# First eight decay steps and first query rows spread by TensorE; the top-lists' turn moved ahead of the last two steps; two jobs in banks of their own

**Profiler page.** How to read it: one execution, slowest core, us unless ns; L and a number is a source line. 1 busy time by engine, 2 the same in 40 slices (tenths; PEclk the granted TensorE clock), 3 DMA queues, 4 the chain that set the end, 5 groups by cost and what they waited for, 6 DMA issues and landing times.

```text
span 836.9 us, 17482 instructions
## 1 busy us (share of the span) xinstructions
PE 783.8 (94%) x6460; PEld 678.3 (81%) x6460; DVE 541.6 (65%) x1024; ACT 508.7 (61%) x1184; POOL 413.8 (49%) x362
## 2 busy tenths in 40 slices
PE   7638999999999999999999999999999999999990
PEld 5526788888888888888888888888888888888880
DVE  6885756666566675666556675576556675565567
ACT  5695755766466665666466655665566655655455
POOL 7767636464255616463355626463364625471311
PEclk9778999999999999999999999999999999999995
DMA  8289898676567857676566757576667758670788
GB/s 279 93 284 226 302 372 214 171 197 196 150 155 192 178 178 165 160 196 193 162 148 193 187 167 161 165 195 190 177 145 189 192 165 230 167 179 16 219 254 288
DMA packets 137637, 160.85 MB, mean 192 GB/s; under 512 B 11856, under 2 KB 108624, under 8 KB 137552
## 3 DMA queue, kind: packets, MB, share of 16 engines
q1 hardware_dynamic: 124832, 142.91, 56.3%
q0 software_dynamic: 12288, 16.79, 12.5%
q10 hardware_dynamic: 432, 0.04, 0.0%
HBM read 117.48 MB, written 42.21 MB: 191 GB/s over the span
## 4 chain that ended last, share of the span: by engine, by line
PE 87%; DMA 3%; SPq 2%; POOL 1%; DVE 1%; issue 1%; ACT 1%; ACTq 0%; DVEq 0%; POOLq 0%
PE y_ps L1699 22%; PE g_ps L1666 21%; PE up_ps L1666 21%; PE m_ps L1542 5%; PE a_ps L1614 4%; PE o_ps L1650 3%; PE m_ps L1596 3%; PE m_ps L1560 2%; PE m_ps L1589 2%; DMA qk_dram<-qk_r 1%; PE o_ps L1639 1%; PE m_ps L1570 1%; SPq L739 1%; DMA ffn_dram<-y_sb,idx_all 1%; DMA w_raw<-w_experts 1%; SPq L695 1%
## 5 line engine op out<-in xcount | busy, mean ns | idle before, releaser
L1666 PE MATMUL up_ps<-xgt,w_r 128*128 128x512 f32 (+1 forms) x792 | 205.8, 395 | 0.0
L1699 PE MATMUL y_ps<-w_r,hid_r 128*128 128x256 f32 x1536 | 205.1, 282 | 0.7 <-DVE hid_r L1493 0.7
L1666 PE MATMUL g_ps<-xgt,w_r 128*128 128x512 f32 (+1 forms) x792 | 201.0, 389 | 3.3 <-ACT xgt L1046 1.8
L1699 PEld LDWEIGHTS y_ps<-w_r,hid_r 128*128 128x128 f32 x1536 | 192.5, 190 | 1.4 <-DVE hid_r L1493 1.0
L1467 DVE SCALAR_TENSOR_TENSOR sg<-sg,g_ps 128x512 f32<-128x512 f32 x123 | 84.2, 684 | 159.9 <-ACT sg L1211 159.9
L887 POOL TENSOR_TENSOR w_r<-w_raw,w_r 128x768 fp32r<-128x768 f32 x64 | 123.1, 1925 | 103.3 <-ACT w_r L1111 103.1
L1666 PEld LDWEIGHTS up_ps<-xgt,w_r 128*128 128x128 f32 x792 | 140.2, 188 | 26.8
L1666 PEld LDWEIGHTS g_ps<-xgt,w_r 128*128 128x128 f32 x792 | 137.7, 189 | 26.1 <-issue 3.6
L1211 ACT ACTIVATE sg<-g_ps 128x512 f32<-128x512 f32 (+1 forms) x132 | 77.1, 584 | 117.0 <-PE g_ps L1666 116.5
L916 POOL DMA_INDIRECT ffn_dram<-y_sb,idx_all x64 | 102.9, 1608 | 64.5 <-DVE y_sb L1369 49.0
L882 POOL TENSOR_SCALAR_AFFINE_SELECT lb_row<-lb_row 128x1024 f32<-128x1024 f32 x62 | 75.8, 1233 | 84.0 <-DMA lb_row<-lb_tiles 83.8
(11 more groups left out here) (246 smaller groups left out, 1021.2 us busy)
## 6 DMA issues: line engine op xcount, KB each, us to landing
lb_row<-lb_tiles SPq DMA_DIRECT2D x62, 512.0 KB, 4.5
w_raw<-w_experts SPq DMA_DIRECT2D x64, 384.0 KB, 3.7
qk_dram<-qk_r SPq DMA_DIRECT2D x32, 512.0 KB, 4.5
k_st<-qk_dram SPq DMA_DIRECT2D x96, 128.0 KB, 3.6
arena<-qk_dram SPq DMA_DIRECT2D x192, 64.0 KB, 3.0
x_all<-x SPq DMA_DIRECT2D x8, 512.0 KB, 9.7
xn_dram<-x_all SPq DMA_DIRECT2D x8, 512.0 KB, 6.6
e_row<-lb_tiles SPq DMA_DIRECT2D x64, 64.0 KB
```

The costliest lines, as they stand in the source:

```text
L1666: mm = pe.matmul(bank[:, 0:width(n)], w_r[:, m, a, at:at + P], xgt[:, b, k, tokens], start=(j == 0 and k == 0), stop=(j == len(passes) - 1 ...
L1699: mm = pe.matmul(y_ps[:, j, :], hid_r[p][:, a, (j - first_tile) * P:(j - first_tile + 1) * P], w_r[:, m, b, DOWN:DOWN + D], start=(m == 0 ...
```

**Timings so far.**

| What | Value |
|---|---|
| median of three runs | 839.39 us (839.04 to 839.81) |
| profiled execution | 838.68 us, span 836.9 us |
| TensorE busy over the span | 783.8 us (94%) |
| TensorE busy in 50 to 60 us | 2.80 us, granted clock 0.52 |
| TensorE busy in 60 to 70 us | 7.08 us, granted clock 0.63 |
| TensorE busy in 70 to 80 us | 7.29 us, granted clock 0.83 |
| TensorE busy in 90 to 100 us | 10.00 us, granted clock 1.00 |
| share of the DMA engines in 50 to 60 us | 1.00 |

**Task.**

```python
qc, kc, vc = map(to_chunks, (q, k, v))
lf = jnp.cumsum(log_f.reshape(b, nc, C, H).transpose(1, 0, 3, 2), axis=-1)
# in each chunk:
o_inter = jnp.einsum('bhid,bhde->bhie', qb * jnp.exp(lb)[..., None], S)
A = jnp.einsum('bhid,bhjd->bhij', qb, kb)
diff = jnp.where(mask, lb[..., :, None] - lb[..., None, :], -jnp.inf)
A = A * jnp.exp(diff)
...
affinity = jnp.transpose(jax.nn.softmax(logits, axis=-1), (0, 2, 1))
gating, idx = jax.lax.top_k(affinity, k)      # k = 128
x_in = x[bidx, idx]
h = silu(x_in @ w_gate) * (x_in @ w_up)
out = zeros.at[bidx, idx].add(gating[..., None] * (h @ w_down))
```

**Patch.** The first eight steps' logs no longer come back from DRAM. TensorE spreads them from the turned logs `lbt[0]` by a product with a broadcast identity column, over a product that puts -1e30 where the mask is shut. ScalarE reads them from PSUM. The query rows of batch 0 are spread in the same way. The four loads and masks of `lb` tiles and the eight loads of `e_row` for batch 0 are gone. Steps 0 to 5 are spread in the head; `top` stands in step 0, then come the spreads of steps 6 and 7 (in steps 0 and 1) and of the rows (in step 2). `kt` of chunk 0 moves from the head to step 1. `t` (1,1) and `kt` (0,2) get `up_ps` banks in place of `m_ps`. The batch-4 tokens are scaled by GpSimd in the head in place of ScalarE in step 2; the loads of weight blocks 2 and 3 are issued ahead of the loop in place of steps 6 and 7; `rows(0)` moves from step 7 to step 2, `weigh_queries` from 7 to 5, the split of `k` (1,0) from step 6 to 7.

```diff
+                def spread_logs(t):
+                    if t == 0:
+                        pe.wait_ge(soft, 6)
+                        pe.wait_ge(lb_turned, 2)
+                    if 2 <= t < FREE - 1:
+                        pe.wait_ge(e_done, t - 1)
+                    pe.matmul(first_logs(t)[:, :], one_r, shut_r.unsqueeze(1).broadcast_to([P, G4, P]), start=True, stop=False,
+                              skip_group_check=True)
+                    for j in range(G4):
+                        r = t * G4 + j
+                        mm = pe.matmul(first_logs(t)[:, j * P:(j + 1) * P], ident[:, r:r + 1].broadcast_to([P, P]),
+                                       lbt[0][:, 0, :], start=False, stop=True, skip_group_check=True)
+                    mm.then_inc(spread_done, 1)
+
+                def spread_rows(kk):
+                    if kk == 0:
+                        pe.wait_ge(m_read, len(FIRST))
+                    else:
+                        pe.wait_ge(lb_turned, 4)
+                    for c in range(TPB):
+                        r = c * H + kk * HH
+                        mm = pe.matmul(first_rows(kk)[:, c * P:(c + 1) * P], ones_wide[:, r * HD:r * HD + P], lbt[0][:, 0, :],
+                                       start=(c == 0), stop=True, skip_group_check=True)
+                    mm.then_inc(rows_spread, 1)
...
+                spread_logs(0)
+                spread_logs(1)
                 make(FIRST[4])
                 make(FIRST[5])
-                make(FIRST[6])
+                spread_logs(2)
+                spread_logs(3)
                 sums(1)
+                spread_logs(4)
+                spread_logs(5)
                 for u in range(LAST):
...
+                    if u < 2:
+                        spread_logs(6 + u)
+                    if u == 2:
+                        for kk in range(KD):
+                            spread_rows(kk)
...
-    SPECIAL = {("gate", 0): ("top", 0, 0), ("gate", 1): None, ("gate", 3): None, ("down", 4): ("t", 1, 1),
+    SPECIAL = {("gate", 0): ("top", 0, 0), ("gate", 1): ("kt", 0, 0), ("gate", 3): None, ("down", 4): ("t", 1, 1),
...
+            if job in (("kt", 0, 2), ("t", 1, 1)):
+                return up_ps[job[2] - 1 if job[0] == "t" else 1]
...
 SyncE, ahead of the loop:
-                sp.wait_ge(d_out, 16)
-                sp.wait_ge(chain[0], CHAIN)
-                for n in range(4):
-                    load_lb(n)
                 store_part(0, 2)
-                store_xn(2)
                 for n in range(2):
                     sp.wait_ge(qk_out[n], 16)
+                load_keys(0)
                 store_part(0, 3)
-                load_keys(0)
+                store_xn(2)
+                load_stacks(0)
                 store_xn(3)
-                load_stacks(0)
+                load_stacks(1)
                 store_lb(1)
-                load_stacks(1)
-                load_rows(0)
+                store_xn(4)
+                sp.wait_ge(d_out, 32)
+
+                sp.wait_ge(row_exp, 1)
                 for n in range(4, 6):
                     load_lb(n)
+                for n in range(2, 4):
+                    load_weights(n)
...
 GpSimd:
+                pool.wait_ge(soft, 2)
                 gates_sum(0)
                 gates_sum(1)
...
-                for n in range(FREE // 2):
-                    mask(n)
...
+                scaled(4)
...
 ScalarE, decays(t):
+                        logs = first_logs(t)[:, j * P:(j + 1) * P] if t < FREE else lb_of(t // 2)[:, h % HH, :]
+                        ins = act.activation(dec_of(t)[:, j, :], logs, ACT.Exp,
                                              bias=neg_lb[:, ch, h:h + 1])
```

More of the change, by code:

```diff
@@ L37 @@
 TOPK_ROUND = 8
+MASKED = -1e30
 def f32(ap):
@@ L117, in build @@
         consts, found, lists = (under[:, n, 1, :] for n in range(3))
+        first_tiles = (w_r[:, 1, 0, 0:P], w_r[:, 1, 0, P:2 * P], ahead[:, 0:TPB * H * HD])
         stat = (consts[:, 0:NT], consts[:, NT:2 * NT], consts[:, 2 * NT:4 * NT].rearrange("p (t n) -> p t n", n=2))
@@ L297, in normed @@
                     act.activation(xt0[:, HI, :, :], t_ps[i % 2][:, :, :], ACT.Copy).then_inc(kept_hi, 1)
+                one_r, shut_r, ones_wide = first_tiles
+                act.wait_ge(consts, 7)
+                act.activation(one_r, ident[:, :], ACT.Copy)
+                act.activation(shut_r, after[:, :], ACT.Copy, scale=MASKED)
+                act.activation(ones_wide.rearrange("p (r d) -> p r d", d=HD), spread(ident[:, 0:TPB * H], HD), ACT.Copy)
                 roots(0)
@@ L466, in mixed @@
     AHEAD = 8
-    XN_STORES = {3: 4, 7: 5, 8: 6, 10: 7}
+    XN_STORES = {7: 5, 8: 6, 10: 7}
     UNDER = {2: (0,), 3: (0, 1), 4: (2, 3), 5: (3, 4), 6: (5, 6), 7: (6, 7)}
@@ L561, in mixed @@
             + [dec_last[:, :, :]] + [attn_raw[:, n, :, :].rearrange("p k (h n) -> p (k h) n", n=P) for n in range(3)]
-        lb_more = [ahead[:, n * HH * P:(n + 1) * HH * P].rearrange("p (h n) -> p h n", h=HH) for n in range(2)]
+        one_r, shut_r, ones_wide = first_tiles
         state, sq = (small[:, n * D:(n + 1) * D].rearrange("p (k n) -> p k n", k=KD) for n in range(2))
@@ L621, in lb_of, with first_logs, first_rows @@
         def lb_of(n):
-            return lb_more[n - 2] if n in (2, 3) else lb_row[n % 2][:, :, :]
-        def lb_here(n):
-            return (lb_in[n], 16) if n < 4 else (lb_in[n % 2], 16 * (n // 2))
+            return lb_row[n % 2][:, :, :]
+        def first_logs(t):
+            return up_ps[1] if t == FREE - 1 else (up_ps[0], o_ps)[t % 2]
+        def first_rows(kk):
+            return g_ps[:, :] if kk == 0 else y_ps[:, 2:4, :].rearrange("p t d -> p (t d)")
         def a_of(t):
@@ L637, in free_at @@
                 return max(0, n - 2)
+            if job == ("y", 0, 0):
+                return order["u", 0, 0] + 1
             return n if bank_of(job) is m_ps else 0
@@ L646, in mixed @@
         xt_in, row_in, masked = pair("xt_in"), sem("row_in"), sem("masked")
-        lb_in = [sem(f"lb_in{n}") for n in range(4)]
+        lb_in, spread_done, rows_spread = pair("lb_in"), sem("spread_done"), sem("rows_spread")
         st_in, qk_out, qk_th, qk_hi, lo_done = pair("st_in"), pair("qk_out"), sem("qk_th"), sem("qk_hi"), sem("lo_done")
@@ L689, in load_rows @@
                 def load_rows(b):
-                    if b >= 1:
-                        sp.wait_ge(qs_done, b)
-                        sp.wait_ge(tot_set, b)
+                    sp.wait_ge(qs_done, b)
+                    sp.wait_ge(tot_set, b)
                     for kk in range(KD):
@@ L977, in _ @@
                 gates_least(0)
-                gates_rounding(1)
+                gates_parts(0)
+                gates_log(0)
                 pool.wait_ge(shift_done, 1)
                 pool.tensor_scalar(shift[:, late], shift[:, late], -1.0, None, ALU.mult).then_inc(shift_done, 1)
-                gates_parts(0)
-                gates_log(0)
                 low_part(0)
-                gates_least(1)
+                gates_rounding(1)
+                low_part(1)
                 pool.wait_ge(v_hi, 1)
@@ L1055, in evacuate @@
                         act.wait_ge(m_done, n + 1)
+                        if ch == 0:
+                            act.wait_ge(m_read, n)
                         if ch >= 2:
@@ L1071, in decays @@
                     ch, g = t // NG, t % NG
-                    act.wait_ge(masked, t // 2 + 1)
+                    if t < FREE:
+                        act.wait_ge(a_step[0], A_STEPS)
+                        act.wait_ge(spread_done, t + 1)
+                    else:
+                        act.wait_ge(masked, (t - FREE) // 2 + 1)
                     if t == FREE - 1:
@@ L1083, in rows @@
                 def rows(b):
-                    act.wait_ge(row_in, 16 * KD * TPB * (b + 1))
-                    act.activation(e_row[:, :, :], e_row[:, :, :], ACT.Exp).then_inc(row_exp, 1)
+                    if b == 0:
+                        for kk in range(KD):
+                            act.wait_ge(rows_spread, kk + 1)
+                            ins = act.activation(e_row[:, kk, :], first_rows(kk), ACT.Exp)
+                    else:
+                        act.wait_ge(row_in, 16 * KD * TPB * b)
+                        ins = act.activation(e_row[:, :, :], e_row[:, :, :], ACT.Exp)
+                    ins.then_inc(row_exp, 1)
                     act.wait_ge(row_exp, b + 1)
@@ L1101, in weights @@
                     act.wait_ge(w_in[n % 2], 16 * (n // 2 + 1))
-                    if n < 2:
+                    if n == 0:
+                        act.wait_ge(row_exp, 1)
+                    if n == 1:
                         act.wait_ge(e_done, FREE)
-                    if n == 1:
                         act.wait_ge(d_out, 32)
@@ L1189, in _ @@
                 sums(0)
+                act.wait_ge(attn_in[2], 32)
+                out_weights()
+                evacuate(FIRST[3])
```

(38 more changed lines are left out.)

34 lines of the change are left out of this document (14 added, 20 removed).

**Outcome.** About level: a run takes 0.45% less time than it did.

| | Before | After |
|---|---|---|
| median | 839.04 us (837.93 to 839.81, 5 runs) | 835.09 us (833.90 to 836.00, 5 runs) |
| profiled execution | 838.68 us, span 836.9 us | 835.36 us, span 833.6 us |
| first expert gate of the loop starts at | 78.54 us | 75.25 us |
| second expert gate starts at | 85.78 us | 80.51 us |
| last product on TensorE ends at | 814.87 us | 812.24 us |

The ratio of the times is 0.9955, with a 95% interval of 0.9945 to 0.9966: the kernel is 3.95 us faster.

A forecast was written before the change was run, and what follows sets the result against it. Waits before the second expert gate were taken as the bound: 5 to 7 us go, new products cost 5 to 6, about 2 of it hidden; net 3 to 4 us earlier, so 835.8 us, range 832.5 to 839.8.

The forecast's parts named there:

- That the head, not the long run, counts: TensorE up to 85.78 us: waits bind this part; what counts is the steady run starting 3 to 4 us earlier.
- The loads and the query store: SyncE's queue: without the broadcast loads the last query store falls from 8.80 to about 3.3 us; TensorE's 2.22 us wait goes.
- The bank shared by two jobs: TensorE before the second expert gate: giving the two jobs their own banks removes a wait of 1.41 us.
- The clock in the head: TensorE before the second expert gate: new products at half clock, with third-chunk stacks held back, could give about 841 us.
- The new products: TensorE, steps 0 to 2: eighteen at 0.3 us, 5 to 6 us; about 2 fit beside list merging, first values some 2 later.
- The earlier request for a weight block: Second weight block, asked for some microseconds earlier: ScalarE's 2.83 us wait, behind TensorE's 1.48 us, mostly goes.
- The front end: VectorE's search that starts the token gather stays as long as it was, so this part moves by about 1 us only.
- The tokens' wait of 1.78 us: TensorE's wait for the first expert's tokens: shortened as ScalarE loses one scaling and splits k after reading the tokens.
- From the second gate on, no gaps to change: TensorE from 85.78 us to the end: runs without gaps worth naming, and the change leaves that work alone.
- The way it could have ended slower: SyncE's waits for rows and weight rounding hold back third-chunk stacks, new products at half clock: about 841 us.

**Why the prediction was right, and which of its steps were not.**

The forecast was 835.8 us, in a range of 832.5 to 839.8; the kernel took 835.09 us against 839.04 us. The direction and the size were right, but that the sum came out within 0.7 us is in part luck: it had no term for TensorE's clock in the head and none for what the loop took back, and it priced the waits that would go and the new products too high. These errors offset each other.

**The main cause.** The head of the kernel, up to the second expert gate (the first product of the second unit of expert work), became 5.27 us shorter (85.78 to 80.51 us), because TensorE waited less there and ran what was left at full clock. From the turn of the top lists on TensorE to that gate, its idle time fell from 7.29 us to 3.02: the waits for the first query stacks and for ScalarE's first gate went, and the one for the tokens shrank. Its busy time fell from 19.14 to 18.38 us, although 3.95 us of new products came in, so the products that were there already took some 4.7 us less, at a granted clock of 1.00 in place of 0.78. The 4.27 us of waiting about pay for the new products; the faster products are about the size of the gain. The clock alone is not enough: idle products that raised it to 1.00 from 50 to 60 us in the kernel before, where the stacks still came late, left it at 840.77 us. Two parts of the change are each needed. With the twelve loads put back into SyncE's queue, read by nobody, the changed kernel took 842.69 us and the second gate started 6.04 us later. With only the shared bank put back it took 839.92 us and the second gate started 5.07 us later. The two do not add up. Each alone takes back the whole gain, in its own way: late stacks hold all the products that stand behind them in TensorE's list, and the shared bank adds a stop behind which the clock fell.

**That the head, not the long run, counts: right.** The head gave 5.27 us, the time 3.95.

**The loads and the query store (without the loads the last store of queries, 8.80 us, should fall to about 3.3): right.** The stack load was issued 3.75 us after the store, and the 2.22 us wait went. But it is not the loads alone. In the kernel before, with its eight loads of query rows left out and its four loads of logs cut to 16 bytes a partition, the stack load still came 6.20 us after the store and the kernel gained only 2.18 us (836.93 us). The change also puts a store of tokens behind the query store; whether that is the remainder was not isolated.

**The bank shared by two jobs, whose wait of 1.41 us should go: the wait went at its place, but the price was wrong both ways.** A new wait of the same length, 1.41 us, came up at 68.33 us, ahead of the update of the state, so TensorE is no less idle for it. What the jobs' own banks save is a second stop close behind the first. With the bank shared again, TensorE stopped for 1.61 us and soon after for 1.42 us; the granted clock was then 0.50 from 72 to 78 us (1.00 with the banks apart), and the work up to the first gate ran long: 2.76 us for six products that take 1.62 us at full clock. From the update of the state to the first gate this cost 4.6 us; the median is 4.83 us longer (839.92 less 835.09, where the kernel before took 839.34 us beside the one and 839.04 beside the other). The Trainium skill, page "TensorE: Matmul & The Clock Gate", section "HAM oscillation — how this bites in real kernels", describes waits between short stretches of products that let the clock fall, so that the next stretch starts slow; the waits of its example are for transfers and 3 to 5 us long. This trace agrees in kind, with shorter stops: one that reads 1.42 us in the idle column cost a further 2.7 us in rows that show no idle time. It need not happen each time: in the kernel before with the loads out and idle products added, the same wait (1.41 us at 70.08 us) left the clock at 1.00 in 70 to 80 us, in the one execution that was profiled.

**The clock in the head, named only as a way to end slower: the term that the sum lacked.** In the kernel before it was granted at 0.63 from 60 to 70 us and at 0.83 from 70 to 80 us, after the change at 1.00 in both, and the products that were there already took some 4.7 us less.

**The new products, priced at 0.3 us each, 5 to 6 us in all, of which 2 us fit beside VectorE's merging of the lists and the rest delays the first values by 2 us: the price too high, the delay about right.** The sum does not close: 5 to 6 us less 2 leave 3 to 4, not 2. The price came from a pair of products that took 0.63 us where the granted clock was 0.63; after the change such a pair takes 0.38 us at 1.00. The products of a step's logs took 1.12 us (59.60 to 60.72 us), as did the next, and the rows 1.70 us (62.77 to 64.47): 3.95 us together, at granted clock 1.00. Yet the scores started 2.96 us earlier than before and the first values only 0.25 us earlier (65.83 for 66.08), so some 2.7 us of what the stacks gave were used up there, by these products and by the lists that VectorE had to merge first. It merged them until 61.09 us, so the first 1.12 us of the new products fit beside that, not 2.

**The earlier request for a weight block (the third, which the prediction calls the second), said to remove most of ScalarE's 2.83 us: the wait went, the reason was wrong.** With the request back at its old place in the list, the changed kernel took 834.76 us. In the kernel before, the block was late since the removed loads stood ahead of it in SyncE's queue: with the row loads left out and the log loads cut short, and its request at the old place, it was asked for at 70.28 us in place of 77.72 and ScalarE did not wait.

**The front end, to move by about 1 us: less than that.** The lists' turn on TensorE came 0.24 us earlier (59.11 us) and the first gather 0.50 us (61.39 us), since VectorE's search stayed as long as it was.

**The tokens' wait of 1.78 us, which should shrink: right.** It is 0.92 us with k's split moved behind ScalarE's copy of the tokens.

**From the second gate on, no gaps to change: wrong.** After the change TensorE waits 1.62 us at 386.6 us, behind a ScalarE that waits 4.82 us for a store of queries. Its last product ends 2.63 us earlier, half of the head's gain. At that wait the lead over the kernel before falls from 4.79 us to 2.96; a further 0.56 us go between 122 and 129 us and 0.33 us between 751 and 758 us, for which no cause was found. A wait at that place also shows in the profiles of the changed kernel with the loads back (1.44 us at 393.2), with the shared bank (1.39 us at 391.1) and with the late weights (1.47 us at 386.3). The same wait shows two batches later, near 575 to 579 us, where idle products were added to the kernel before (0.77 us, and 1.13 us with the loads out as well), and not at all in the kernel before, nor with the loads alone out. So the loop has places with no slack, at which a store that comes a little late is felt; why it comes late there was not found. The profiled executions are single ones, so how often this happens is open too.

**The way it could have ended slower, at about 841 us, with the third chunk's stacks held back and the new products at half clock:** it did not happen. The third chunk's stacks were asked for at 71.87 us (74.68 before), no scores waited for them, and the new products ran at a granted clock of 1.00. A near relative is what the changed kernel with the loads put back shows, at 842.69 us: there the first stacks came late, and the first of the new products behind them ran at the lower clock.

**What to carry to other kernels.**

Price a wait of TensorE not by its idle time alone: look at the granted clock behind it, since the work that follows may run at half speed and show no idle time at all. Compare the busy time of a stretch as well as its idle time. Price new products at the clock that they will run at, not at that of the stretch they are put into. When a transfer is late, look at what stands ahead of it in its queue before moving its request, and when a head gets shorter, look in the loop behind it for the places without slack that will take some of it back.

**What the runs showed of the hardware that had not been expected.**

Products in the gaps and full clock are not the same as speed: with 40 idle products the clock between 50 and 60 us rose from 0.52 to 1.00 and the kernel became 1.66 us slower (840.77 us for 839.11).

A small part of the head's start turned on VectorE and GpSimd. VectorE's subtraction of two operands in SBUF took 1.23 us before, while GpSimd added the gate logits beside it, and 0.42 us after, when GpSimd waits for it. VectorE's timeline before:

```profile
28.17 1.23 DVE L1435 TENSOR_TENSOR qs<-qs,peak 128x256 f32<-128x256 f32 x1
```

GpSimd's timeline before:

```profile
28.12 1.00 POOL L936 TENSOR_TENSOR ahead<-qs,delta_row 128x384 f32<-128x384 f32 x1
```

VectorE's timeline after:

```profile
28.76 0.42 DVE L1465 TENSOR_TENSOR qs<-qs,peak 128x256 f32<-128x256 f32 x1
```

The Trainium skill, page "SBUF — State Buffer", section "Who interferes with whom", says that a VectorE instruction with two inputs in SBUF contends with a GpSimd instruction that reads SBUF; these rows agree, with 0.81 us. It did not shorten the head by itself: the first stage ended about 0.6 us later after the change (this subtraction starts at 28.76 in place of 28.17 us), so the search for the lists began at the same time, 32.92 us in place of 32.94.
